# Last two probability tiles through free score banks, and a second expert block ahead of the last mixing

## The chip, the cores and the metric

One Trainium2 chip, 8 cores. Each core runs the same program on one batch element of 8 (512 tokens of 128 features), with all weights copied to every core. There is no traffic between cores. The metric is device microseconds of the slowest core for one execution.

## What is computed

A layer norm, 16-head attention with relative positions, a residual, a second layer norm, a mixture of 32 experts with 4 chosen for each token, and a shared expert:

```python
n = layernorm(x)
Q, K, V = heads(n @ Wq.T + bq), heads(n @ Wk.T + bk), heads(n @ Wv.T + bv)   # 16 heads of 8
scores = (Q @ K.T + einsum('bhid,ijd->bhij', Q, rel_table[rel_pos])) / sqrt(8)
attn = softmax(scores) @ V
x = x + layernorm(attn @ Wo.T + bo)
n = layernorm(x)
w = softmax(n @ gw + gb)            # top 4 of the best 4 groups of experts are kept
y = sum_e w_e * ((silu(n @ w1_e + b1_e) * (n @ w3_e + b3_e)) @ w2_e + b2_e)
z = (silu(n @ sw1 + sb1) * (n @ sw3 + sb3)) @ sw2 + sb2
out = x + layernorm(y + z)
```

## The kernel before, in words

**Attention by tiles.** The queries are cut into 64 tiles (`TILES`) of 8 queries by 16 heads, so that the 128 rows of a tile are (head, query) pairs and its 512 columns are keys. For tile t TensorE (PE) computes the scores into the score bank `S[t % 4]` (`content`, L1246, and `position`, L1255). VectorE (DVE) takes the negated row maximum (L730). ScalarE (ACT) writes exp of the scores to `probs[t % 6]` in SBUF and adds up the sums (L1012). PE transposes the four 128x128 pieces of `probs` into a PSUM bank (`transpose_probs`, whose transposes stand under the helper's line, L1121). ACT or DVE moves that bank to `probsT` in SBUF (`move_probs`, L1020 on ACT, L737 on DVE; `on_act(t)` says which: even tiles and 47, 49, 59 on ACT, the other odd ones on DVE). Last, PE mixes the values with the probabilities, 16 tiles (a group g) at a time, in 16 rounds of matmuls (`mix_values`, L1282) into the bank `O`.

**The eight PSUM banks.** Four score banks `S[0]` to `S[3]`, two banks `T[0]`, `T[1]` for the transposes (`NTB = 2`), `O`, and `Y`. Tile t is transposed into `T[t % 2]`, so the transposes of tile t have to wait until tile t - 2 has been moved out of that bank. The score banks of the last tiles are read for the last time by the exp of tiles 60 to 63; afterwards they serve the experts: `A13 = [S[1], S[2], S[0], O]` take the inputs of the expert blocks, `C = [T[0], S[3]]` the spread gate weights, `CW[0] = S[3]` the transposed gate weights of the first half.

**The order of the work is written out by hand.** Each engine has one loop over steps t = 0 to 67 (`TILES + LAG`, `LAG = 4`). On PE an even step t gives the scores of tiles t and t + 1, then the transposes of tiles t - 4 and t - 3. So step 64 transposes tiles 60 and 61, and step 66 tiles 62 and 63. Every fourth step (t = 63, 67) issues four steps of mixing; at t = 67 these are the last four of group 2. Each wait of an engine holds back everything behind it on that engine.

**The two halves and the expert blocks.** Tokens are worked in two halves of 256. The first half's attention is divided, projected and normed, and its gate computed, inside the loop over tiles. The blocks m = 0 to 33 (17 a half: the shared expert, and 16 pairs of routed experts) come after it. Block m has `expert_in(m)` (six matmuls of 256 columns, L1329 to L1331), silu on ACT (L1075), for a routed pair `expert_weights(m)` (one matmul, L1344) and a product on DVE (L858), `hidden(m)` on DVE (L864), and four steps later `expert_out` (L1359). The first blocks belong to the first half and need no mixing of the last group.

**The stretch of the change.** `EARLY = 1` places `expert_in(0)` at the end of step 67, ahead of the mixing of group 3. That mixing has 8 steps of two rounds (`MIX[3] = 8`). Ahead of its step 4 comes `spread_reciprocals(1)` (L1293), which waits for reciprocals from DVE (L746 to L748) and GpSimd (POOL, L548). Ahead of its step 7 comes `weightsT(0)` on PE (L1313), the transposes of the first half's gate weights. Then the loop over m starts on PE: `expert_in(1)` and `expert_weights(1)`, then `expert_in(2)`, `expert_weights(2)` and `project(1)` (L1127, L1130), and so on. `expert_weights(1)` waits for `cwT_hl` and `cwT`: ACT writes them (L1065, L1067) after L1313, and DVE completes the first (L848). On ACT the order is silu(0), L1065, L1067, `take_attention(1)` (L1027, which waits for all mixing), silu(1). On DVE it is L848, hidden(0), `divide(1)` (L754, behind L1027), then the product and hidden of block 1. From `project(1)` runs the chain of the second half: statistics, second norm (DVE L785, ACT L1041), its transposes (PE L1121), logits, gate exponentials (ACT L1058, between two table loads at L1052 and L1075), gate weights on DVE.

The helper of the line L1121 and the piece of the step loop that places the early blocks:

```python
if 0 <= t - TILES - LAG + EARLY < EARLY:
    if t - TILES - LAG + EARLY == 0:
        pe.wait_ge(s_w13, 2)
        pe.wait_ge(s_w2, 48)
    pe.wait_ge(s_e, t - LAG + 1)
    expert_in(t - TILES - LAG + EARLY)
```

Of the kernel before, what the change touches and what calls it, by code (L numbers as in the profile page):

```python
# [26 lines left out]
NT = SEQ // P  # L27
QT = P // HEADS
TILES = SEQ // QT
# [30 lines left out]
NS, NTB = 4, 2  # L60
NE = 6
# [15 lines left out]
NORM_STEPS = {2: 4, 3: 2, 4: 2, 5: 2}  # L77
GATE_ALSO = {9: 3, 10: 2, 11: 1, 12: 1, 13: 1, 14: 2}
GATE_STEPS = {t: 1 for t in range(59, TILES + LAG)}
EARLY = 1  # L80
ALSO_ACT = (47, 49, 59)
PIECES = 6
WARM = (3, 5, 1, 1, 2, 5)
# [6 lines left out]
def on_act(t):  # L90

    return t % 2 == 0 or t in ALSO_ACT


def moved(t, act):

    return sum(on_act(n) == act for n in range(t + 1))
# [27 lines left out]
def program(nc, x, Wq, bq, Wk, bk, Wv, bv, Wo, bo, rel, gw, gb, w1, b1, w3, b3, w2, b2,  # L125
            sw1, sb1, sw3, sb3, sw2, sb2, out):
    ctx = ExitStack()
    with ctx:
        def sb(name, shape, dt=F32):
            return ctx.enter_context(nc.sbuf_tensor(name, shape, dt))  # L130

        def sem(name):
            return ctx.enter_context(nc.semaphore(name))
# [58 lines left out]
        probs = sb("probs", [P, NE, SEQ])  # L192
        probsT = sb("probsT", [P, 2, NT * HEADS, P])
# [37 lines left out]
        S = [ctx.enter_context(nc.psum_tensor(f"S{i}", [P, SEQ], F32)) for i in range(NS)]  # L231
        T = [ctx.enter_context(nc.psum_tensor(f"T{i}", [P, SEQ], F32)) for i in range(NTB)]
# [77 lines left out]
        s_tv = sem("probsT_by_vector")  # L310
# [51 lines left out]
        def buffer(m):  # L362

            return m % NA13 if m < NB else (m - NB + 1) % (NA13 - 1)

        def last_in(m):

            return max((n for n in range(m) if buffer(n) == buffer(m)), default=None)

        def half(n):  # L370
            return slice(n * HN, (n + 1) * HN)
# [220 lines left out]
        def _(dve):  # L592
# [76 lines left out]
            for k in range(2):  # L669
                at = slice(2 * k * ROWS, (2 * k + 1) * ROWS)  # L670
# [25 lines left out]
            for k in range(2):  # L696
                at = slice(2 * k * ROWS, (2 * k + 1) * ROWS)
# [34 lines left out]
            def move_probs(t):  # L732
                g, at = t // PER, (t % PER) * QT
                if g >= 2:
                    dve.wait_ge(s_pv, g - 1)
                dve.wait_ge(s_et, t + 1)
                V.tensor_copy(probsT[:, g % 2, :, at:at + QT],  # L737
                              T[t % NTB][:, :].rearrange("p (n i) -> p n i", i=QT)).then_inc(s_tv, 1)


            def reciprocals(n):
# [109 lines left out]
            def hidden(m):  # L851

                k, a, last = block_of(m)[1], buffer(m), last_in(m)
                dve.wait_ge(s_silu, m + 1)
                if k:
                    n = spread_blocks(m)
                    dve.wait_ge(s_c, n)
                    V.scalar_tensor_tensor(act1[:, a, :], C[n % 2][:, 0:HN], 1.0 / CW_SCALE, act1[:, a, :], ALU.mult,  # L858
                                           ALU.mult).then_inc(s_g, 1)
                    dve.wait_ge(s_g, n)  # L860
                if last is not None:
                    dve.wait_ge(s_y, last + 1)
                bias = sb3_c if k == 0 else b3_c[:, k - 1:k]
                V.scalar_tensor_tensor(h_sb[:, a, :], A13[a][:, HN:], bias, act1[:, a, :], ALU.add, ALU.mult) \  # L864
                    .then_inc(s_h, 1)
# [9 lines left out]
            for t in range(TILES + LAG):  # L875
# [6 lines left out]
                if t >= LAG and t % 2 == 0:  # L882
                    for n in (t - LAG, t - LAG + 1):
                        if not on_act(n):
                            move_probs(n)
# [59 lines left out]
        def _(act):  # L945
            A = nc.scalar
# [68 lines left out]
            def move_probs(t):  # L1015
                g, at = t // PER, (t % PER) * QT
                if g >= 2:
                    act.wait_ge(s_pv, g - 1)
                act.wait_ge(s_et, t + 1)
                A.activation(probsT[:, g % 2, :, at:at + QT], T[t % NTB][:, :].rearrange("p (n i) -> p n i", i=QT),  # L1020
                             ACT.Copy).then_inc(s_ta, 1)

            def take_attention(n):
# [45 lines left out]
            def silu(m):  # L1069
                k, a, last = block_of(m)[1], buffer(m), last_in(m)  # L1070
                act.wait_ge(s_ab, m + 1)
                if last is not None:
                    act.wait_ge(s_h, last + 1)
                bias = sb1_c if k == 0 else b1_c[:, k - 1:k]
                A.activation(act1[:, a, :], A13[a][:, 0:HN], ACT.Silu, bias=bias).then_inc(s_silu, 1)  # L1075

            for t in range(TILES + LAG):
                if t % 2 == 0:
                    for n in (t - LAG, t - LAG + 1):
                        if n >= 0 and on_act(n):  # L1080
                            move_probs(n)
                    if t == AT["attn_out"]:
                        take_attention(0)
                    for n in (t, t + 1):
                        if n < TILES:
                            probabilities(n)
                if t in AT["rows_out"]:
                    take_rows(AT["rows_out"].index(t))
                if t == AT["values_out"]:
                    act.wait_ge(s_vp, 1)  # L1090
                    act.wait_ge(s_mask, N_MASK)
                    A.activation(v_pad[:, :, :].rearrange("p n (a b) -> p n a b", a=HG)[:, :, :, 0:DK],
                                 Y[:, :].rearrange("p (n a d) -> p n a d", a=HG, d=DK), ACT.Copy).then_inc(s_v, 1)
                if t == AT["normedT_out"]:
                    take_second(0)
                if t == AT["gate_exp"]:
                    gate_exp(0)
# [18 lines left out]
        def _(pe):  # L1116
            M = pe.matmul

            def transpose_tokens(bank, src, nt):
                for t in range(nt):  # L1120
                    last = pe.transpose(bank[:, t * P:(t + 1) * P], src[:, t, :], ident[:, :])  # L1121
                return last
# [31 lines left out]
            for t in range(NT):  # L1154
                pe.wait_ge(s_xn1, t + 1)
                bank, at = (XT_B[0], 0) if t == 0 else (XT_B[1], t - 1)
# [34 lines left out]
            for c in range(COLG):  # L1191
                at = slice(c * ROWS, (c + 1) * ROWS)
# [65 lines left out]

            def transpose_probs(t):
                pe.wait_ge(s_e, t + 1)  # L1260
                if t >= NTB:
                    act = on_act(t - NTB)
                    pe.wait_ge(s_ta if act else s_tv, moved(t - NTB, act))
                if t == 1:
                    pe.wait_ge(s_kf, 1)
                transpose_tokens(T[t % NTB], probs[:, t % NE, :].rearrange("p (j n) -> p j n", j=NT), NT) \
                    .then_inc(s_et, 1)

            def mix_values(g, step):
# [36 lines left out]
            def logits(n):  # L1306
                pe.wait_ge(s_xT2, n + 1)
                from_tokens(Y[:, HN:], x2T, gw_sb[:, :], bias_parts[:, P:P + EXPERTS], HT, EXPERTS).then_inc(s_lg, 1)
# [8 lines left out]
            def expert_in(m):  # L1317

                (n, k), a, last = block_of(m), buffer(m), last_in(m)
                if m % NB == 0:  # L1320
                    pe.wait_ge(s_x2, n + 1)
                if A13[a] is O and last is None:
                    pe.wait_ge(s_ao, HALVES)
                if last is not None:
                    pe.wait_ge(s_h, last + 1)
                at = half(n)
                for w in range(2):
                    bank = A13[a][:, w * HN:(w + 1) * HN]
                    M(bank, w13_hi[:, w, k, :], x2_hl[:, 0, at], start=True, stop=False)  # L1329
                    M(bank, w13_hi[:, w, k, :], x2_hl[:, 1, at], start=False, stop=False)  # L1330
                    last = M(bank, w13_lo[:, w, k, :], x2_hl[:, 0, at], start=False, stop=True)  # L1331
                last.then_inc(s_ab, 1)
# [30 lines left out]
            for t in range(TILES + LAG):  # L1363
                if t % 2 == 0:
                    if t < TILES:
                        content(t)
                        content(t + 1)
                        position(t)
                        position(t + 1)
                    if t >= LAG:  # L1370
                        transpose_probs(t - LAG)
                        transpose_probs(t - LAG + 1)
# [29 lines left out]
                if t == AT["logits"]:  # L1402
                    logits(0)
# [7 lines that stand above are left out]
            for step in range(MIX[NT - 1]):  # L1411
# [5 lines left out]
            for m in range(HALVES * NB + LAG_Y):  # L1417
                if m < HALVES * NB:
                    if m >= EARLY:
                        expert_in(m)  # L1420
# [37 lines left out]
```

## Time and profile before

| what | value |
|---|---|
| median of 3 runs | 155.18 us |
| the runs | 154.43, 155.18, 162.41 us |
| the profiled execution | 155.28 us |
| its span on the slowest core (core 3) | 153.6 us |
| spans of the other cores | 152.0 to 153.2 us |
| busy, share of the span | PE 93%, DVE 76%, ACT 64%, POOL 42% |

The span runs from the first to the last instruction of a core; the profiled execution's own time is 1.68 us longer.  All times of the trace are counted from the start of core 3's span.

### The profile page before, as it was taken

Reading aid. Unit: us, or ns where it says so; the run is one execution under the profiler, and the core shown is the slowest. Engines: PE = TensorE matmul, PEld = TensorE weight load, DVE = VectorE, ACT = ScalarE, POOL = GpSimd, SP = SyncE. Lnnn points to the kernel's source line nnn. Section 1 sums busy time; section 2 is a strip of 40 time slices with the busy share of each in tenths; the row PEclk is TensorE's granted clock in tenths of the full one; section 3 lists DMA queues with packets and bytes.
Section 4 is the critical chain, followed back from the end, with each engine's and each line's share of the span. In section 5 each row is a group of like instructions: output and inputs, shape, how many; then the busy total and the mean of one; then the engine's idle time right before and its main releaser. Section 6 shows DMA issues by size and latency. Waiting matters only on the chain.

```text
span 153.6 us, 4545 instructions; the slowest of 8 cores (152.0 to 153.6 us)
## 1 busy us (share of the span) xinstructions
PE 143.5 (93%) x1762; PEld 112.6 (73%) x1762; DVE 116.7 (76%) x316; ACT 98.5 (64%) x246; POOL 63.9 (42%) x88
## 2 busy tenths in 40 slices
PE   5998999999999999999998999899999999999970
PEld 4866366666567878878765776687999799999960
DVE  2777999797975877775899779726997897787663
ACT  3338699777667877855989899715579535343310
POOL 6288479799999995399011000020110000010001
PEclk9999999999999999999999999999999999999996
DMA  3001123004687207600000000000000000001001
GB/s 93 12 16 44 55 83 92 11 0 140 152 173 237 62 4 171 124 0 4 2 4 0 0 4 2 4 4 0 0 4 2 0 0 6 0 0 38 0 0 34
DMA packets 7039, 6.07 MB, mean 40 GB/s; under 512 B 739, under 2 KB 6378, under 8 KB 7018
## 3 DMA queue, kind: packets, MB, share of 16 engines
q1 hardware_dynamic: 6640, 5.64, 14.2%
q8 instruction: 14, 0.23, 0.6%
q10 hardware_dynamic: 378, 0.14, 0.3%
q14 instruction: 7, 0.06, 0.1%
HBM read 5.01 MB, written 0.77 MB: 38 GB/s over the span
## 4 chain that ended last, share of the span: by engine, by line
PE 56%; issue 15%; ACT 12%; DVE 11%; POOL 4%; POOLq 1%; DVEq 0%; ACTq 0%
PE T L1121 10%; PE O L1282 8%; ACT probs L1012 8%; PE S L1255 6%; PE S L1246 5%; DVE neg_max L730 4%; PE T L1359 4%; PE S L1329 3%; PE S L1330 2%; PE S L1331 2%; POOL qp L514 2%; PE T L1137 2%; PE Y L1214 1%; DVE probsT L737 1%; PE Y L1130 1%
## 5 line engine op out<-in xcount | busy, mean ns | idle before, releaser
L730 DVE TENSOR_REDUCE neg_max<-S 128x1 f32<-128x512 f32 x64 | 41.1, 685 | 12.4 <-PE S L1255 11.9
L1012 ACT ACTIVATE probs<-S,neg_max 128x512 f32<-128x512 f32 x64 | 43.5, 691 | 2.8 <-DVE neg_max L730 2.7
L1121 PE MATMUL T<-ident,probs 128*128 128x128 f32 x256 | 33.7, 273 | 0.9 <-ACT probsT L1020 0.6
L1121 PEld LDWEIGHTS T<-ident,probs 128*128 128x128 f32 x256 | 28.6, 141 | 2.2 <-issue 0.9
L1020 ACT ACTIVATE probsT<-T 128x512 f32<-128x512 f32 x35 | 20.8, 600 | 14.0 <-PE T L1121 13.7
L485 POOL TENSOR_TENSOR stats<-stats,mhalf 128x2 f32<-128x2 f32 (+1 forms) x7 | 5.2, 746 | 56.4 <-DVE stats L619 56.4
L1075 ACT ACTIVATE act<-S,late_cols 128x256 f32<-128x256 f32 x30 | 14.2, 474 | 17.0 <-PE S L1331 16.0
L1246 PE MATMUL S<-k_stack,qc 96*32 96x512 f16 (+11 forms) x320 | 20.1, 340 | 1.1 <-ACT k_stack L1003 0.4
L737 DVE COPY probsT<-T 128x512 f32<-128x512 f32 x29 | 19.8, 682 | 1.0 <-PE T L1121 1.0
L1255 PE MATMUL S<-toep,qp 128*128 128x264 f16 (+23 forms) x128 | 18.5, 267 | 0.0
L864 DVE SCALAR_TENSOR_TENSOR h_sb<-S,late_cols,act 128x256 f32<-128x256 f32 x30 | 14.5, 484 | 5.2 <-PE O L1359 3.8
L1255 PEld LDWEIGHTS S<-toep,qp 128*128 128x128 f16 x128 | 9.4, 98 | 12.2 <-issue 11.5
L1282 PE MATMUL O<-probsT,v_pad 128*32 128x128 f32 x512 | 16.7, 275 | 0.0
L1329 PE MATMUL S<-x_hl,w_hi 128*128 128x256 f16 x60 | 16.4, 273 | 0.0
L1331 PE MATMUL S<-x_hl,w_lo 128*128 128x256 f16 x60 | 16.4, 273 | 0.0
L1330 PE MATMUL S<-x_hl,w_hi 128*128 128x256 f16 x60 | 16.4, 273 | 0.0
L504 POOL TENSOR_TENSOR qc<-q_stack,groupmask 96x512 f16<-96x512 f16 (+2 forms) x20 | 15.8, 820 | 0.4 <-DVE qc L707 0.4
L1282 PEld LDWEIGHTS O<-probsT,v_pad 128*32 128x32 f32 x512 | 13.3, 110 | 2.7 <-issue 2.7
L514 POOL TENSOR_TENSOR qp<-q_rows,phase 128x2048 f16<-128x2048 f16 (+1 forms) x4 | 12.9, 3227 | 3.8 <-ACT q_rows L989 3.8
L1012 ACT ACTIVATION_READ_ACCUMULATOR probs<-S,neg_max 128x1 f32 x64 | 13.4, 209 | 0.0
L1246 PEld LDWEIGHTS S<-k_stack,qc 96*32 96x32 f16 x320 | 6.4, 96 | 7.1 <-issue 4.1
L537 POOL TENSOR_TENSOR w_lo<-w,w_hi 128x384 f16<-128x384 f32 (+1 forms) x12 | 10.5, 875 | 1.0
(214 smaller groups left out, 221.1 us busy)
## 6 DMA issues: line engine op xcount, KB each, us to landing
toep<-embedding_lines_dram SPq DMA_DIRECT2D x2, 192.0 KB
k_stack<-splits_dram SPq DMA_DIRECT2D x3, 128.0 KB, 2.5
q_stack<-splits_dram SPq DMA_DIRECT2D x3, 96.0 KB, 2.1
x_in<-in_L_attn_x SPq DMA_DIRECT2D x1, 256.0 KB, 3.3
splits_dram<-h_sb SPq DMA_DIRECT2D x1, 256.0 KB, 2.1
out_dram<-xn SPq DMA_DIRECT2D x2, 128.0 KB, 1.8
splits_dram<-act SPq DMA_DIRECT2D x1, 192.0 KB, 2.6
w<-in_L_ffn_sw SPq DMA_DIRECT2D x2, 64.0 KB, 3.0
```

The lines of the kernel that those rows point to most:

```text
L514: pool.tensor_tensor(out=qp[:, tiles, :, :], in0=q_rows[:, g, at, :].unsqueeze(3).to_broadcast([P, n, HEADS, QT]), in1=phase[:, :].unsquee ...
L730: V.tensor_reduce(neg_max[:, t:t + 1], S[t % NS][:, :], AX, ALU.max, negate=True).then_inc(s_m, 1)
L737: V.tensor_copy(probsT[:, g % 2, :, at:at + QT], T[t % NTB][:, :].rearrange("p (n i) -> p n i", i=QT)).then_inc(s_tv, 1)
L1012: A.activation(probs[:, t % NE, :], S[t % NS][:, :], ACT.Exp, bias=neg_max[:, t:t + 1], accum_out=sums[:, t:t + 1]).then_inc(s_e, 1)
L1020: A.activation(probsT[:, g % 2, :, at:at + QT], T[t % NTB][:, :].rearrange("p (n i) -> p n i", i=QT), ACT.Copy).then_inc(s_ta, 1)
L1121: last = pe.transpose(bank[:, t * P:(t + 1) * P], src[:, t, :], ident[:, :])
L1246: M(S[t % NS][c * ROWS:(c + 1) * ROWS, left:right], qc[:, c, t, :, :].rearrange("p h i -> p (h i)"), k_stack[:, c, side, left:right], star ...
L1255: last = M(S[t % NS][:, left:right], qp[:, t, :, :].rearrange("p h i -> p (h i)"), toep[:, side, k, at + left:at + right], start=False, st ...
L1282: last = M(O[c * ROWS:(c + 1) * ROWS, g * P:(g + 1) * P], v_pad[:, j * COLG + c, h * ROWS:(h + 1) * ROWS], probsT[:, g % 2, j * HEADS + c ...
L1329: M(bank, w13_hi[:, w, k, :], x2_hl[:, 0, at], start=True, stop=False)
L1330: M(bank, w13_hi[:, w, k, :], x2_hl[:, 1, at], start=False, stop=False)
L1331: last = M(bank, w13_lo[:, w, k, :], x2_hl[:, 0, at], start=False, stop=True)
```

## The change

Three edits. `EARLY` goes from 1 to 2. A new function `probsT_bank(t)` names the bank into which tile t is transposed and from which it is moved: `T[t % 2]` as before up to tile 61, `S[0]` for tile 62 and `S[3]` for tile 63. `transpose_probs` waits for the move of tile t - 2 only up to tile 61.

```diff
-EARLY = 1
+EARLY = 2
...
+        def probsT_bank(t):
+
+            return T[t % NTB] if t < TILES - 2 else (S[0] if t % 2 == 0 else S[3])
...
                 V.tensor_copy(probsT[:, g % 2, :, at:at + QT],
-                              T[t % NTB][:, :].rearrange("p (n i) -> p n i", i=QT)).then_inc(s_tv, 1)
+                              probsT_bank(t)[:, :].rearrange("p (n i) -> p n i", i=QT)).then_inc(s_tv, 1)
...
-                A.activation(probsT[:, g % 2, :, at:at + QT], T[t % NTB][:, :].rearrange("p (n i) -> p n i", i=QT),
+                A.activation(probsT[:, g % 2, :, at:at + QT], probsT_bank(t)[:, :].rearrange("p (n i) -> p n i", i=QT),
                              ACT.Copy).then_inc(s_ta, 1)
...
             def transpose_probs(t):
                 pe.wait_ge(s_e, t + 1)
-                if t >= NTB:
+                if t >= NTB and t < TILES - 2:
                     act = on_act(t - NTB)
                     pe.wait_ge(s_ta if act else s_tv, moved(t - NTB, act))
...
-                transpose_tokens(T[t % NTB], probs[:, t % NE, :].rearrange("p (j n) -> p j n", j=NT), NT) \
+                transpose_tokens(probsT_bank(t), probs[:, t % NE, :].rearrange("p (j n) -> p j n", j=NT), NT) \
                     .then_inc(s_et, 1)
```

With `EARLY = 2` the step loop issues `expert_in(0)` at the end of step 66, behind the transposes of tiles 62 and 63 and a wait for the exp of tile 62, and `expert_in(1)` at the end of step 67, behind the last four mixing steps of group 2 and a wait for the exp of tile 63. The loop over m then starts with `expert_weights(1)`. The two waits for the expert weights (`s_w13`, `s_w2`) come with `expert_in(0)` and so a step earlier. No instruction is added or taken away on any engine, apart from waits.

## Rows read from the trace of the kernel before

**Rows 1.** Spans of the cores: the slowest and the fastest.

```profile
core 3: 153.6 us, clock 0.990
core 5: 152.0 us, clock 1.000
```

**Rows 2.** The page, part 1: busy time (share) and instructions of each engine.

```profile
PE 143.5 (93%) x1762; PEld 112.6 (73%) x1762; DVE 116.7 (76%) x316; ACT 98.5 (64%) x246; POOL 63.9 (42%) x88
```

**Rows 3.** Busy time by stretch; the first number is its length.

```profile
core 3: us, PE busy (x) PEld busy (x) DVE busy (x) ACT busy (x) POOL busy (x), PEclk, DMA share, GB/s
...
108.00:120.00 12.00, 11.75 (x108) 10.89 (x105) 10.01 (x38) 9.32 (x23) 1.39 (x2) 1.00 0.01 2
120.00:135.00 15.00, 14.91 (x133) 13.68 (x134) 12.56 (x47) 6.25 (x14) 0.00 (x0) 1.00 0.01 2
```

**Rows 4.** Timeline of TensorE, 95.7 to 100.3: start, us, what [idle before, releaser].

```profile
95.72 1.09 PE L1121 MATMUL T<-ident,probs 128*128 128x128 f32 x8
...
97.42 0.86 PEld L1121 LDWEIGHTS T<-ident,probs 128*128 128x128 f32 x8 [0.84 <-ACT probs L1012]
97.45 1.06 PE L1121 MATMUL T<-ident,probs 128*128 128x128 f32 x8 [0.63 <-ACT probsT L1020]
...
98.44 1.08 PE L1282 MATMUL O<-probsT,v_pad 128*32 128x128 f32 x32
...
99.45 0.28 PE L1329 MATMUL S<-x_hl,w_hi 128*128 128x256 f16 x1
...
100.21 1.95 PE L1282 MATMUL O<-probsT,v_pad 128*32 128x128 f32 x64
```

**Rows 5.** Timeline of ScalarE, VectorE and GpSimd, 96.6 to 101.

```profile
96.61 0.21 ACT L1012 ACTIVATION_READ_ACCUMULATOR probs<-S,neg_max 128x1 f32 x1
96.70 0.60 ACT L1020 ACTIVATE probsT<-T 128x512 f32<-128x512 f32 x1
96.92 0.69 DVE L737 COPY probsT<-T 128x512 f32<-128x512 f32 x1 [0.57 <-PE T L1121]
...
98.61 0.69 DVE L737 COPY probsT<-T 128x512 f32<-128x512 f32 x1 [0.47 <-PE T L1121]
...
100.88 1.06 POOL L548 TENSOR_TENSOR recip_q<-recip_hl,eye 128x512 f16<-128x512 f16 x1 [17.67 <-DVE recip_hl L748]
```

**Rows 6.** Timeline of TensorE, 102 to 106.4.

```profile
102.10 0.39 PE L1293 MATMUL Y<-recip_q,spread 128*128 128x256 f16 x2
...
103.87 0.42 PE L1313 MATMUL S<-ident,cwx 128*96 128x128 f32 x2
...
104.80 0.28 PE L1329 MATMUL S<-x_hl,w_hi 128*128 128x256 f16 x1
...
105.46 0.27 PE L1344 MATMUL S<-cwT_hl,bc_sel 128*128 128x256 f16 x1
...
106.34 0.27 PE L1127 MATMUL Y<-bias_parts,bias_scales 128*128 128x256 f16 x1
```

**Rows 7.** Timeline of ScalarE and VectorE, 104.3 to 106.6.

```profile
104.74 0.42 DVE L848 SCALAR_TENSOR_TENSOR cwT_hl<-S,cwT_hl 32x256 f16<-32x256 f32 x1 [3.93 <-ACT cwT_hl L1065]
...
105.13 0.39 ACT L1027 ACTIVATE xnT<-O 128x256 f32<-128x256 f32 x1
...
105.62 0.43 DVE L754 SCALAR_TENSOR_TENSOR attnT<-Y,xnT 128x256 f32<-128x256 f32 x1
105.67 0.47 ACT L1075 ACTIVATE act<-S,late_cols 128x256 f32<-128x256 f32 x1
...
106.17 0.42 DVE L858 SCALAR_TENSOR_TENSOR act<-S,act 128x256 f32<-128x256 f32 x1
```

**Rows 8.** Timeline of the second half's norm, 112.8 to 114.1.

```profile
112.89 0.16 DVE L785 SCALAR_TENSOR_TENSOR shift<-stats 128x2 f32<-128x2 f32 x1
...
113.09 0.88 ACT L1041 ACTIVATE normed<-x,shift,stats 128x128 f32<-128x128 f32 x2
...
114.05 0.25 PEld L1121 LDWEIGHTS Y<-ident,normed 128*128 128x128 f32 x2
```

**Rows 9.** Timeline of the gate's exponentials and the stall behind them, 115.7 to 120.2.

```profile
115.73 1.28 ACT L1052 ACT_TABLE_LOAD   x1
...
120.06 0.28 PE L1344 MATMUL T<-cwT_hl,bc_sel 128*128 128x256 f16 x1 [0.31 <-DVE act L858]
```

## The prediction

> **What bounds the kernel now.** I read the spans of the cores first: the slowest takes 153.6 us and the fastest 152.0 [rows 1], so cores that do the same work already lie 1.6 us apart, and anything under that is fine detail. All positions below are of the slowest core. The page's busy times name TensorE: 93% of the span against 76% for VectorE and 64% for ScalarE [rows 2]. Busy time by stretch shows that this holds for the blocks of the experts: matmuls fill 11.75 of 12.00 us from 108 to 120 and 14.91 of 15.00 us from 120 to 135, at a granted clock of 1.00, the upper of its two levels (2.4 GHz) [rows 3]. So what counts is how many idle microseconds TensorE has, and whether an order of work creates or removes them. The chain of work that ended last agrees, as more than half of it is TensorE's.
>
> The timeline then gives the idle time that the change is about. The eight transposes of tiles 60 and 61 begin at 95.72. Those of tiles 62 and 63 have their first weight load only at 97.42, after 0.84 us in which nothing could be loaded; the matmul row shows 0.63 us, because the ends of the transposes before run on in the array [rows 4]. The row of the matmuls names the move of tile 60 as releaser. The move begins on ScalarE at 96.70 and takes 0.60, so it ends at 97.30, and 0.12 later TensorE loads [rows 4, 5]. The exp of tile 63 is not what it waits for: its sum is read out by 96.61 + 0.21 = 96.82 [rows 5]. The bank is the cause.
>
> **The change part by part.** *1. The waits for the two moves go.* The loads of tiles 60 and 61 end at 97.42 - 0.84 = 96.58. Tile 62 can follow at once. Its exp was finished before tile 63's began. Tile 63 would be asked for half a group later, at 96.58 + 0.86 / 2 = 97.01, and its exp is done at 96.82: 0.19 to spare. The stall of 0.84 is gone in full if that margin holds. As a load after an idle stretch starts without the usual lead of a tenth over its matmul, I take 0.80, between 0.76 and 0.84.
>
> The target banks S[0] and S[3] are new for the moves. No row shows these two operations on a score bank. The nearest rows are the same copies from the T banks, 0.60 on ScalarE and 0.69 on VectorE, with the same shape [rows 5]; below it lies nothing that would make the read of another bank cheaper, above it nothing either, and I take 0 with both ends within 0.05. The move of tile 62 is on ScalarE and starts when that of tile 60 ends (97.30) instead of 98.17. It pulls silu's table load forward, to a time in which ScalarE is idle. The move of tile 63 waited 0.47 us for its transposes before 98.61 [rows 5] and goes up by about that. Behind it on VectorE stand the reciprocals and then GpSimd's product at 100.88, 1.06 long [rows 5], which ends at 101.94, just ahead of the matmul that needs it at 102.10 [rows 6]. It will end near 101.47.
>
> *2. expert_in(0) goes from behind the last mixing of group 2 to ahead of it.* Six matmuls, the same cost, only the order. It needs the expert weights one step earlier. GpSimd, which prepares them, had nothing to do for 17.67 us before 100.88 [rows 5], so the last piece was done by 83.2: price 0, with 14 us of cover.
>
> *3. expert_in(1) comes ahead of the mixing of group 3.* The same six matmuls between two stretches of mixing cost 100.21 - 99.45 = 0.76 on TensorE, from start to start [rows 4]. In the loop of the blocks they cost 105.46 - 104.80 = 0.66 [rows 6]; a change from float32 to float16 weights costs the extra tenth. Its bank S[2] has been free since the exp of tile 62. The mixing of group 3 therefore starts at 100.21 - 0.80 + 0.76 = 100.17, and between 100.13 and 100.21 by the ends above. So the mixing of group 3, the spread of the reciprocals, the transposes of the gate weights, and the end of all mixing stand 0.04 us earlier, nearly where they were. The gain of the stall has been spent on work done early, and it comes back only where that work is missing later.
>
> *4. The loop over the blocks starts without expert_in(1).* Mixing is through at 104.80 - 0.04 = 104.76. Before, TensorE filled the next 0.66 us with expert_in(1) and issued expert_weights(1) at 105.46. What the latter waits for, VectorE's completion of the gate weights, ends at 104.74 + 0.42 = 105.16 [rows 7], now 105.12. With the hand-over of 0.04 us it starts at 105.16. That is a new wait of 0.40 us, behind which expert_in(2) and everything else on TensorE is queued. The gain at this point is 105.46 - 105.16 = 0.30 us. So of 0.80, 0.40 turns into this wait, and some 0.10 goes into one more change of weight type.
>
> *5. How much of 0.30 reaches the end.* project(1) moves from 106.34 to 106.04 [rows 6]. It needs VectorE's division, 105.62 + 0.43 = 106.05, now 106.01 [rows 7]: just in time, or 0.02 late. On ScalarE, silu(1) at 105.67 stood behind the end of expert_in(1); now only take_attention, 105.13 + 0.39 = 105.52 less 0.04, is ahead of it. It starts at 105.50 and the product on VectorE at about 106.01 instead of 106.17, as the division ends then [rows 7]. VectorE is thus 0.16 earlier. From there to 116 it is nearly filled and carries the second norm: its shift at 112.89, ScalarE's norm at 113.09 for 0.88, and then the transposes, loaded at 114.05 [rows 8]. There the norm ends at 113.97, only 0.08 before TensorE loads. With VectorE and ScalarE 0.16 earlier and TensorE 0.30, TensorE waits here: 0.16 + 0.08 = 0.24, less a hand-over of 0.03, leaves 0.21. The chain of logits, the table load at 115.73 and the stall of 0.31 at 120.06 [rows 9] all start from these transposes and move with them. After that TensorE is full to the end [rows 3]. Forecast: 0.21 to 0.30, I take 0.25 us. Against the profiled execution, 153.6 of span and 1.68 around it, that is 155.28 - 0.25 = 155.03. The median shown is 0.10 lower than that execution, so 155.18 - 0.25 = 154.9 us.
>
> A rule weighed here: the Trainium skill, Perfetto Trace Analysis, section Optimization Strategy under Identifying Performance Opportunities, says that a gap which repeats on the engine that should be saturated can mean that SBUF or PSUM has too few buffers for the next tile. The row with 0.84 agrees on the cause, since a bank was missing and not a result. By the rule alone the whole 0.84 would be won, which is the first rival; the sum above gives 0.25, because the time won is refilled and then waited for.
>
> **The rivals.** *A, the stall comes back in full.* If TensorE finds no wait at expert_weights(1), the gain is 0.84: 155.18 - 0.84 = 154.3. For it speaks that TensorE bounds nine tenths of the span. Against it speaks the 105.16 in rows 7, which depends on L1313 at 103.87 [rows 6], and that only on the mixing ahead of it.
>
> *B, nothing arrives.* TensorE gets its 0.30 at 105.46, but the second norm and the gate's table loads pace the middle of the blocks and hold the stall of rows 9 where it was, or the fresh hand-overs take it: 155.2. For it speaks the margin of only 0.08 at 114.05; against it that VectorE itself starts 0.16 earlier.
>
> *C, slower.* The block of 0.76 stands ahead of the last mixing, but the stall stays: the change doesn't do what it says, as the transposes of tile 63 are still late for the exp or the read-out of its sum. Then all of group 3's mixing, the gate weights and project(1) come up to 0.76 later, and expert_weights(1) starts at 105.16 + 0.76 = 105.92 in place of 105.46. That costs 0.46, on ScalarE and VectorE up to 0.60: 155.18 + 0.5 = 155.7. It decides once the mixing of group 3 starts after 100.21 + 0.30 = 100.51, which wants 0.34 more than I reckon with, against a margin of 0.19. So tile 63 would have to be held by 0.53.
>
> **How the numbers follow.** Forecast 0.50, A 0.12, B 0.26, C 0.12. None of the cases reaches 2%, 3.1 us, which is about what a measurement of this kernel can tell from no change. What could is only something that no row hints at, for which I leave 0.02 on the side of faster and 0.02 on that of slower, and 0.96 for within 2%. The profiled execution and the two lower runs lie from 154.43 to 155.28, so a single median is good to some 0.4 us. The range takes in A less 0.4 and C plus 0.4: 153.9 to 156.1. The forecast's own would be 154.5 to 155.3.
>
> **What would show it right or wrong.** Right: the transposes of tiles 62 and 63 show as one train with those of 60 and 61, sixteen in about 1.9 us; expert_in(0) near 97.6; a mixing of group 3 that starts within 0.1 of where it did, counted from tile 60's transposes (4.49 us before); ahead of expert_weights(1) a new idle stretch on TensorE of 0.3 to 0.5, released by L848; project(1) 0.2 to 0.3 earlier on the same count; and from there an even lead to the end. Wrong: an idle stretch left ahead of tile 63's transposes (C), no idle stretch ahead of L1344 (A), or a stall at 114 or 120 that has grown by the lead (B). A difference between the two kernels ahead of 95.72, where their instructions are the same, would be no effect of the change, and would show how much a span wanders.

## The result, and the profile after

The changed kernel takes 154.61 us (median), against 154.99 us before in the same comparison. The ratio is 0.9977, with a 95% interval of 0.9968 to 0.9987: 0.36 us faster, between 0.20 and 0.50. The time lies inside the forecast range, the change is far below 2%, and the forecast's 0.25 us lies inside this interval, under its middle. One of the three times shown before, 162.41 us, was a disturbed run and plays no part in the comparison.

The spans first. The cores of one execution again lie over a microsecond apart, and the slowest is another one:

```profile
core 0: 152.9 us, clock 0.991
...
core 5: 153.0 us, clock 0.991
...
core 6: 151.7 us, clock 0.990
```

A quarter of a microsecond can't be read from such spans. It can be read from a **ruler**: the stretch from the first transpose of tile 60 to the last DMA issue. That last issue, before the change (core 3) and after it (core 0):

```profile
151.29 0.39 SPq L445 DMA_DIRECT2D out_dram<-xn  x1
```

```profile
150.67 0.39 SPq L449 DMA_DIRECT2D out_dram<-xn  x1
```

Ahead of tile 60 all kernels here do the same, so the ruler holds nearly all that an edit can move. Before it is 151.29 - 95.72 = 55.57 us on core 3, and 55.56 to 55.58 on the eight cores. The wandering between cores lies ahead of it, as tile 60 comes at 94.15 us on one core and at 95.72 on another. After the change it is 55.18 us on every core (to 0.01): **0.39 us less**. Each ruler comes from the eight cores of one profiled execution; how far it moves from one execution to the next was not measured.

Core 0 after the change, TensorE from tile 60 to the last mixing (timeline: start, us, what, [idle before, releaser]); it answers to [rows 4]:

```profile
95.49 1.09 PE L1125 MATMUL T<-ident,probs 128*128 128x128 f32 x8
...
96.42 1.04 PE L1125 MATMUL S<-ident,probs 128*128 128x128 f32 x8
...
97.29 0.27 PE L1333 MATMUL S<-x_hl,w_hi 128*128 128x256 f16 x1
...
98.04 1.08 PE L1286 MATMUL O<-probsT,v_pad 128*32 128x128 f32 x32
...
99.06 0.28 PE L1333 MATMUL S<-x_hl,w_hi 128*128 128x256 f16 x1
...
99.81 1.95 PE L1286 MATMUL O<-probsT,v_pad 128*32 128x128 f32 x64
```

The sixteen transposes are one train, with no idle time in brackets. Tile 62 follows tile 60 by 0.93 us, where it was 97.45 - 95.72 = 1.73 before. The mixing of group 3 starts 4.32 us behind tile 60, before 4.49. The next view is the same timeline at the start of the blocks, which answers to [rows 6] and [rows 7]:

```profile
103.82 0.65 PE L1286 MATMUL O<-probsT,v_pad 128*32 128x128 f32 x16
...
104.33 0.38 ACT L1071 ACTIVATE cwT<-S 32x256 f32<-32x256 f32 x1
104.34 0.42 DVE L852 SCALAR_TENSOR_TENSOR cwT_hl<-S,cwT_hl 32x256 f16<-32x256 f32 x1 [4.34 <-ACT cwT_hl L1069]
104.73 0.38 ACT L1031 ACTIVATE xnT<-O 128x256 f32<-128x256 f32 x1
...
104.82 0.10 PEld L1348 LDWEIGHTS S<-cwT_hl,bc_sel 128*128 128x128 f16 x1 [0.62 <-DVE cwT_hl L852]
104.85 0.27 PE L1348 MATMUL S<-cwT_hl,bc_sel 128*128 128x256 f16 x1 [0.38 <-DVE cwT_hl L852]
...
105.22 0.42 DVE L758 SCALAR_TENSOR_TENSOR attnT<-Y,xnT 128x256 f32<-128x256 f32 x1
...
105.56 0.41 DVE L862 SCALAR_TENSOR_TENSOR act<-S,act 128x256 f32<-128x256 f32 x1
...
105.61 0.27 PE L1348 MATMUL T<-cwT_hl,bc_sel 128*128 128x256 f16 x1
105.70 0.10 PEld L1131 LDWEIGHTS Y<-bias_parts,bias_scales 128*128 128x128 f16 x1
105.72 0.27 PE L1131 MATMUL Y<-bias_parts,bias_scales 128*128 128x256 f16 x1
```

The new wait is there, ahead of expert_weights(1): 0.38 us of idle matmuls, released by VectorE's part of the gate weights. By then TensorE has used up the time that it saved by having the block done. From here on the lead is fixed. Counted from tile 60, in us:

| point | before | after | lead |
|---|---|---|---|
| transposes of tile 62 | 1.72 | 0.93 | 0.79 |
| mixing of group 3 | 4.49 | 4.32 | 0.17 |
| expert_weights(1) | 9.74 | 9.36 | 0.38 |
| project(1) | 10.62 | 10.23 | 0.39 |
| second norm's transposes, loads | 18.33 | 17.95 | 0.38 |
| matmul behind the gate's stall | 24.34 | 23.96 | 0.38 |
| last DMA issue | 55.57 | 55.18 | 0.39 |

(Means over the eight cores; each lies within 0.02 of all of them.) The stall at the gate is as before, only earlier. It answers to [rows 9]:

```profile
115.11 1.28 ACT L1056 ACT_TABLE_LOAD   x1
...
119.45 0.28 PE L1348 MATMUL T<-cwT_hl,bc_sel 128*128 128x256 f16 x1 [0.31 <-DVE act L862]
```

### The profile page after: what moved, and what is told of

Read it like the earlier page. It is cut to its first block, busy times and chain, and to the rows that moved or that the text cites. A ratio compares the mean times of both kernels' runs of the same rounds, so it can differ in the third digit from the quotient of the medians.

```text
span 152.9 us, 4543 instructions; the slowest of 8 cores (151.7 to 153.0 us)
## 1 busy us (share of the span) xinstructions
PE 143.4 (94%) x1762; PEld 112.6 (74%) x1762; DVE 116.5 (76%) x316; ACT 98.4 (64%) x246; POOL 63.9 (42%) x88
## 4 chain that ended last, share of the span: by engine, by line
PE 57%; issue 15%; ACT 12%; DVE 11%; POOL 3%; POOLq 1%; DVEq 0%; ACTq 0%
PE T L1125 9%; PE O L1286 9%; ACT probs L1016 8%; PE S L1259 5%; PE S L1250 5%; DVE neg_max L734 4%; PE T L1363 4%; PE T L1141 3%; PE S L1333 3%; PE S L1335 2%; PE S L1334 2%; POOL qp L518 2%; PE Y L1218 1%; DVE probsT L741 1%; PE Y L1134 1%
## 5 line engine op out<-in xcount | busy, mean ns | idle before, releaser
L1125 PE MATMUL T<-ident,probs 128*128 128x128 f32 x248 | 32.7, 273 | 0.3 <-DVE probsT L741 0.2
L1125 PEld LDWEIGHTS T<-ident,probs 128*128 128x128 f32 x248 | 27.8, 141 | 1.3 <-issue 0.9
L1024 ACT ACTIVATE probsT<-T 128x512 f32<-128x512 f32 x34 | 20.2, 601 | 13.2 <-PE T L1125 12.8
L741 DVE COPY probsT<-T 128x512 f32<-128x512 f32 x28 | 19.1, 682 | 0.6 <-PE T L1125 0.6
```

The lines of the kernel that those rows point to most:

```text
L741: V.tensor_copy(probsT[:, g % 2, :, at:at + QT], probsT_bank(t)[:, :].rearrange("p (n i) -> p n i", i=QT)).then_inc(s_tv, 1)
L1024: A.activation(probsT[:, g % 2, :, at:at + QT], probsT_bank(t)[:, :].rearrange("p (n i) -> p n i", i=QT), ACT.Copy).then_inc(s_ta, 1)
```

## The experiments

The theory to test: the banks win 0.79 us, and the early second block takes part of it away again, since it empties the place where TensorE waits for the gate weights. The rival: the early block carries the gain. Further on: what comes next once a wait is gone. Each run's ruler is given beside the ratio of its timed runs to those of the kernel before, as the ruler resolves hundredths and the ratio a few tenths of a microsecond. The runs are called e1 to e7, by the first part of their labels.

**Each part alone.** e1, the banks without the early block (against the changed kernel):

```diff
-EARLY = 2
+EARLY = 1
```

> Only the banks of tiles 62 and 63 change; the second expert block stays in the loop behind the last mixing. The ruler in every run is TensorE's stretch from the transposes of tile 60 to the last DMA issue: 55.57 us before, 55.18 us with the whole change. Main theory (the gain is the stall of 0.8 at tile 62, of which the whole change gives back some 0.4 as a wait at expert_weights(1), because the block that filled that time was moved away): the stall is gone, expert_in(1) is there again to fill the time, so 0.65 to 0.8 us less than before (ruler 54.8 to 54.9), more than the whole change gains. The last mixing starts 0.8 earlier; the spread of the reciprocals then waits some 0.1 for GpSimd. Rival (the early second block is what carries the gain, and the banks alone only move the idle time): 0 to 0.3 us less than before, ruler 55.3 or more.

Ruler 54.89, 0.68 less than before; ratio 0.9941 (0.9911 to 0.9971). The theory holds and the rival falls: on the ruler the banks alone give more than the whole change, 0.68 against 0.39. (The intervals of the timed ratios just touch.) The timeline shows what is next (core 1, tile 60 at 94.56):

```profile
98.22 1.95 PE L1286 MATMUL O<-probsT,v_pad 128*32 128x128 f32 x64
...
99.14 1.05 POOL L552 TENSOR_TENSOR recip_q<-recip_hl,eye 128x512 f16<-128x512 f16 x1 [17.10 <-DVE recip_hl L752]
100.25 0.11 PEld L1297 LDWEIGHTS Y<-recip_q,spread 128*128 128x128 f16 x2 [0.34 <-POOL recip_q L552]
```

The mixing of group 3 starts 3.66 us behind tile 60, and the loads of the spread wait until GpSimd is done: 0.34 idle where the same place had 0.20 in the changed kernel.

e2, the early block without the banks (against the kernel before):

```diff
-EARLY = 1
+EARLY = 2
```

> The kernel before with EARLY = 2 and the old banks. Main theory: the stall stays, the last mixing starts 0.62 us later (0.76 for the block, less one change of weight type), the gate weights come as much later, expert_weights(1) follows them: 0.35 to 0.45 us slower than before, ruler 55.9 to 56.0. Rival (the second block ahead of the mixing is a gain of its own, or neutral, since TensorE does the same work in total): 0 to 0.2 faster, ruler 55.4 to 55.6.

Ruler 56.01, 0.44 more than before; ratio 1.0038 (1.0012 to 1.0065). Core 0, tile 60 at 94.54: the stall ahead of tile 62 stays, and the wait for the gate weights comes on top.

```profile
96.26 1.06 PE L1121 MATMUL T<-ident,probs 128*128 128x128 f32 x8 [0.62 <-ACT probsT L1020]
...
99.68 1.95 PE L1282 MATMUL O<-probsT,v_pad 128*32 128x128 f32 x64
...
104.72 0.27 PE L1344 MATMUL S<-cwT_hl,bc_sel 128*128 128x256 f16 x1 [0.38 <-DVE cwT_hl L848]
```

This is the outcome of the slower rival, C, with the stall kept by its bank and not by a late exp. Its price of 0.46 for TensorE was right. The two parts do not simply add: -0.68 + 0.44 = -0.24, and together they give -0.39. The difference of 0.15 is the wait for GpSimd, which only the banks alone run into: e6 below takes that wait away and gains 0.15.

**The new wait itself.** First e3, with the gate weights transposed sooner, which takes the cause of the wait away (against the changed kernel):

```diff
-BY = dict(spread=4, weightsT0=7, divide=1, ...
+BY = dict(spread=4, weightsT0=5, divide=1, ...
```

> The whole change, and the transposes of the first half's gate weights ahead of step 5 of the last mixing instead of step 7, so that expert_weights(1) finds them done. Main theory: the wait of 0.38 at expert_weights(1) is gone, but project(1) now comes up against VectorE's division, which waits for the end of all mixing and can't be sooner: TensorE waits 0.3 to 0.4 there instead, and the end moves by 0.05 at most against the whole change (ruler 55.1 to 55.2). Rival (the wait at expert_weights(1) is what the change lost, all of it): 0.38 less than the whole change, ruler 54.8.

Ruler 54.98, 0.20 less than the changed kernel; ratio to before 0.9952 (0.9926 to 0.9977). Neither expectation came in. The wait at expert_weights(1) is gone and a wait for the division stands at project(1), as the theory said, but the division itself came 0.19 sooner, which it had held to be impossible. Core 1, tile 60 at 94.47:

```profile
103.39 0.28 PE L1348 MATMUL S<-cwT_hl,bc_sel 128*128 128x256 f16 x1
...
103.52 0.38 ACT L1031 ACTIVATE xnT<-O 128x256 f32<-128x256 f32 x1 [0.70 <-PE O L1286]
...
104.01 0.42 DVE L758 SCALAR_TENSOR_TENSOR attnT<-Y,xnT 128x256 f32<-128x256 f32 x1 [0.62 <-ACT xnT L1031]
...
104.49 0.10 PEld L1131 LDWEIGHTS Y<-bias_parts,bias_scales 128*128 128x128 f16 x1 [0.33 <-DVE attnT L758]
```

The releaser of L1031, ScalarE's copy of the mixed values, tells why. Here it is TensorE's mixing, and the copy starts 103.52 - 94.47 = 9.05 behind tile 60. In the changed kernel it starts at 104.73 - 95.49 = 9.24, with no idle time, right behind the two copies of the gate weights on the same queue, though the mixing has ended by 103.82 + 0.65 - 95.49 = 8.98. So in the changed kernel the division comes no sooner than ScalarE's queue lets it: gate weights, mixed values, then the division. With that queue free the mixing itself holds it, and TensorE still waits 0.33 for it.

Second e7, with the wait left as it is and filled with work (against the changed kernel):

```diff
-                    if m >= EARLY:
+                    if m >= EARLY and m != 2:
                         expert_in(m)
+                    if m == 1:
+                        expert_in(2)
```

> The whole change, with expert_in(2) ahead of expert_weights(1), so that TensorE works through the 0.38 us in which it waited there. If that wait alone were what the change lost: ruler 54.8. If, as the run with the gate weights sooner suggests, project(1) is bound by VectorE's division 10.2 us behind tile 60's transposes, whatever TensorE does before it: the wait only moves to project(1) and the ruler stays at 55.15 to 55.2.

Ruler 55.17, the changed kernel's to 0.01, as the second branch said. TensorE works where it waited, then stands at project(1) (core 0, tile 60 at 94.75):

```profile
104.32 0.27 PE L1348 MATMUL S<-cwT_hl,bc_sel 128*128 128x256 f16 x1
...
104.96 0.28 PE L1131 MATMUL Y<-bias_parts,bias_scales 128*128 128x256 f16 x1 [0.25 <-DVE attnT L758]
```

Its timed ratio is 1.0002 (0.9977 to 1.0028). The ruler's lead of 0.40 would be 0.9974, just below that interval. What the ruler leaves out, the stretch ahead of tile 60, is the same program in every kernel, and in this profile tile 60 comes at up to 95.73 us. I take the ruler for the effect of the edit; the timed runs alone would not tell it from no change. In the seven other comparisons, that of the whole change among them, the ruler's difference lies inside the timed interval.

**Two stretches of mixing together, and the reciprocals.** e4: the banks, expert_in(0) ahead, expert_in(1) back in the loop (against the changed kernel; `EARLY` is 1 again):

```diff
-                if 0 <= t - TILES - LAG + EARLY < EARLY:
+                if t == TILES + LAG - 2:
...
-                    expert_in(t - TILES - LAG + EARLY)
+                    expert_in(0)
```

> The banks of the change, expert_in(0) ahead of the last mixing of group 2 as in the change, and expert_in(1) back in the loop. The two stretches of mixing then follow each other. Main theory: two changes of weight type fewer on TensorE, so the last mixing starts 0.9 us earlier than before; but GpSimd's product for the reciprocals is done only 5.65 us behind tile 60's transposes, so the spread of the reciprocals waits about 0.2, and the lead is cut to some 0.7 (ruler 54.85), the same as with the banks only. Rival (the reciprocals do not bind): 0.9 us less than before, ruler 54.65.

Ruler 54.89, to the hundredth that of the banks alone; ratio 0.9963 (0.9934 to 0.9992). The lead in the mixing is there, and all of it is waited away at the spread, which stands 5.69 behind tile 60 in e1 and e4 alike (core 1, tile 60 at 94.73):

```profile
97.28 2.83 PE L1286 MATMUL O<-probsT,v_pad 128*32 128x128 f32 x96
...
100.42 0.11 PEld L1297 LDWEIGHTS Y<-recip_q,spread 128*128 128x128 f16 x2 [0.58 <-POOL recip_q L552]
100.42 0.39 PE L1297 MATMUL Y<-recip_q,spread 128*128 128x256 f16 x2 [0.31 <-POOL recip_q L552]
```

e5, the same with the spread one step later:

```diff
-BY = dict(spread=4, ...
+BY = dict(spread=5, ...
```

> The kernel with the banks and only expert_in(0) ahead, and the spread of the reciprocals ahead of step 5 of the last mixing instead of step 4. Theory of the reciprocals (with the spread at step 4 TensorE lost 0.38 us waiting for GpSimd's product, and that alone hid what two fewer changes of weight type give): the wait is gone, ruler 54.5, 1.0 to 1.1 us less than before. Rival (VectorE's division or the gate weights pace the start of the blocks, so that time won in the mixing is lost again at project(1)): ruler stays at 54.8 to 54.9.

Ruler 54.50, **1.07 less than before**; ratio 0.9929 (0.9913 to 0.9944), the best of all kernels here on the ruler: it beats the kernel before by 0.87 to 1.35 us in the timed runs, and the change by 0.68 on the ruler. Of waits only the usual 0.20 of a hand-over is left in this place (core 1, tile 60 at 95.32):

```profile
97.87 3.26 PE L1286 MATMUL O<-probsT,v_pad 128*32 128x128 f32 x112
101.06 0.11 PEld L1297 LDWEIGHTS Y<-recip_q,spread 128*128 128x128 f16 x2 [0.20 <-POOL recip_q L552]
...
104.00 0.27 PE L1348 MATMUL S<-cwT_hl,bc_sel 128*128 128x256 f16 x1
...
104.87 0.27 PE L1131 MATMUL Y<-bias_parts,bias_scales 128*128 128x256 f16 x1
```

And e6, the banks alone with that same later spread:

> The kernel with the banks only, and the spread ahead of step 5. Theory of the reciprocals: TensorE's loads sat 0.34 us there where 0.20 is usual, so the ruler falls by 0.14 to 54.75; the difference to the kernel with expert_in(0) ahead, 0.25, is then what the two changes of weight type cost. Rival: no change at 54.89.

Ruler 54.74, expected 54.75; ratio 0.9959 (0.9940 to 0.9977). The step from this kernel to the one before it, 0.24 us, is the price of the two hand-overs between mixing and other work that it has more. Against this kernel the early second block of the change costs 55.18 - 54.74 = 0.44, as much as in e2. So that order has two costs: the gate weights' way through ScalarE and VectorE, which e3 moves out of the way for 0.20, and the way from the end of the mixing to the division, which has no block left to hide it (TensorE's 0.33 in e3).

## Why the prediction was right, and where its steps were off

*The bound and the stall.* Right. The bank was the cause, tile 63's exp was in time, and the stall gave 0.79 of the 0.80 put down for it. e2 shows that without the banks it stays. With them the sixteen transposes are the train that was forecast.

*New banks for the moves, earlier need of the expert weights: nothing.* Right for the time. VectorE's copy from S[3] takes 0.67 where the one from the T bank took 0.69, ScalarE's 0.60 in both.

*The mixing of group 3 starts 0.04 earlier.* A mis-sized term: it was 0.17. I charged the early block 0.76, with one more change "of weight type". There is none more. The hand-over from the transposes of tiles 62 and 63 to the mixing, which the kernel before had, is gone, as an expert block follows the transposes without one: 97.29 - 96.42 = 0.87, against 98.44 - 97.45 = 0.99 [rows 4], so 0.12 less. The block itself takes 98.04 - 97.29 = 0.75. Thus 4.49 - 0.79 - 0.12 + 0.75 = 4.33, and 4.32 was measured. This sign was missed: the forecast had the start within 0.1 of where it was.

*A new wait of 0.40 at expert_weights(1), released by VectorE.* Right in its place and cause, and near in size. The matmul row shows 0.38 idle. From start to start the wait costs a little more: without it, in e3, expert_weights(1) stands 103.39 - 94.47 = 8.92 behind tile 60 and not 9.36, so 0.44. The reason is the hand-over from VectorE, for which I took 0.04: it was 104.85 - (104.34 + 0.42) = 0.09. The lead at this point was 0.38 and not 0.30: 0.13 more from the mixing, 0.05 less by the hand-over.

*VectorE only 0.16 earlier, so TensorE would wait at the second norm.* This step failed. By the forecast the product would start 106.01 - 95.72 = 10.29 behind tile 60. Before it stood at 10.45 (106.17 - 95.72), and it came at 10.07: 0.38 earlier, VectorE's lead as large as TensorE's. Of the 0.22 by which the forecast had it late, 0.13 is the mis-sized mixing term. The other 0.09 is that I let the product follow the division by the division's whole 0.43; the two start 105.56 - 105.22 = 0.34 apart, though the division's row is 0.42 long. No lead was lost at 114 or at the gate, so 0.38 reached the end where I took 0.25. Of these 0.13 us, 0.08 stood already at expert_weights(1), and 0.05 is the wait at the norm that did not come. The sign for project(1), 0.2 to 0.3 earlier, was missed too: it came 0.39 earlier.

*What bound project(1).* I called the division just in time or 0.02 late, and so it was. In the changed kernel the division ends at 105.22 + 0.42 = 105.64 and project(1)'s weights load at 105.70, while its matmul starts at 105.72, 0.11 behind the one before it, the same distance as before the change (106.34 - 106.23), where nothing held it. The two bounds meet. So e7, which frees TensorE's side alone, gains 0.01, and e3, which moves both, gains 0.20. What the forecast did not see is that the wait and the division share one cause, the gate weights in ScalarE's queue.

*The rivals.* A, the stall in full, did not come, and e7 shows it would not have come with that wait filled either. B fell: nothing downstream took the lead. C's price is real, but only without the banks. The rule on gaps of the Trainium skill (Perfetto Trace Analysis, Optimization Strategy) had the cause right. It speaks of a gap that repeats and here it was a single one, but the trace agrees on the cause: with a free bank each for tiles 62 and 63 the gap of 0.84 was gone. As much as its 0.79 arrived in no kernel until the order behind it was changed as well (e5).

## What to carry to other kernels

When a stall goes, follow the queue to the next wait, and ask of each moved piece of work which wait it had been hiding. Here the block moved forward had covered the gate weights' way through two engines and part of the way to the division, so an edit that looked like help cost 0.29 of the 0.68 that its partner gave. To judge tenths of a microsecond, count from the last point ahead of which all is the same: that ruler agreed to 0.02 us over the eight cores of an execution, where their spans lay 1.6 us apart before and 1.3 after.

## What the runs showed of the hardware that was not expected

Around the mixing, TensorE's weight loads stand idle for 0.17 to 0.21 us at each hand-over ("issue" in the rows: the profile shows nothing that they wait for), and e5 against e6 gives 0.12 us of time for each. The prediction and the expectations put this down to the change between float32 and float16. The rows speak against it. The gap is also there between mixing and the transposes of the gate weights, both float32, in the changed kernel (core 0):

```profile
103.47 0.17 PEld L1317 LDWEIGHTS S<-ident,cwx 128*96 128x96 f32 x2 [0.20 <-issue]
...
103.82 0.38 PEld L1286 LDWEIGHTS O<-probsT,v_pad 128*32 128x32 f32 x16 [0.18 <-issue]
```

and it is not there from the float32 transposes to the float16 block (loads that end at 96.31 + 0.91 = 97.22, next load at 97.19):

```profile
96.31 0.91 PEld L1125 LDWEIGHTS S<-ident,probs 128*128 128x128 f32 x8
...
97.19 0.10 PEld L1333 LDWEIGHTS S<-x_hl,w_hi 128*128 128x128 f16 x1
```

The attention loop shows the same without any mixing. Between `content`, float16 weights of 32 columns, and `position`, float16 weights of 128, there is a gap; from `position` to the float32 transposes there is none (changed kernel, core 0):

```profile
51.11 0.34 PEld L1250 LDWEIGHTS S<-k_stack,qc 96*32 96x32 f16 x16 [0.17 <-issue]
51.66 0.34 PEld L1259 LDWEIGHTS S<-toep,qp 128*128 128x128 f16 x4 [0.21 <-issue]
52.01 0.91 PEld L1125 LDWEIGHTS T<-ident,probs 128*128 128x128 f32 x8
```

So the type is not the cause. What the gaps in these rows have in common is a change to or from weights of 32 columns. No run varied the width by itself, so whether it is the width, or something that goes with it, stays open.
